# Output projection of the last batch: one PSUM bank per half row

### Which function is being tuned?

```python
q = rope(layernorm(x) @ Wq); k = rope(ctx @ Wk); v = ctx @ Wv
probs = softmax(q @ k.T / sqrt(32))
x1 = x + (probs @ v) @ Wo                 # output projection, residual
xn = layernorm(x1)
logits = xn @ gate.T; top 2 of 16 experts, weights w from the softmax
out = x1 + sum_e w_e * (silu(xn @ g_e.T) * (xn @ u_e.T)) @ d_e
```

### Which lines change?

The first half row of the last batch goes to `ps_o` as before. The other three go to banks of the two score buffers `ps_s`, which have two banks each: the second half row to the first bank of `ps_s[1]`, the third to the second bank of `ps_s[0]`, the fourth to the second bank of `ps_s[1]`. TensorE no longer waits for VectorE before these three, and VectorE reads each half row from its bank.

```diff
+        def out_bank(p, o):
+            if p == B - 1 and o:
+                return ps_s[o % 2][:, 2 * (o // 2):2 * (o // 2) + 2, :].rearrange("p r s -> p (r s)")
+            return ps_o[:]
...
-                    if part == 0 and i:
+                    if part == 0 and i and (p < B - 1 or o == 0):
                         pe.wait_ge(x1_done, p * OUTS + o)
...
-                            mm = pe.matmul(ps_o[:], a[p % 2][:, c, t * P:(t + 1) * P], w[:, c, h * (D // 2):(h + 1) * (D // 2)],
+                            mm = pe.matmul(out_bank(p, o), a[p % 2][:, c, t * P:(t + 1) * P], w[:, c, h * (D // 2):(h + 1) * (D // 2)],
...
-                    dve.tensor_tensor(x1[:, t, bass.ts(o % 2, D // 2)], ps_o[:], x[:, t, bass.ts(o % 2, D // 2)],
+                    dve.tensor_tensor(x1[:, t, bass.ts(o % 2, D // 2)], out_bank(p, o), x[:, t, bass.ts(o % 2, D // 2)],
```

### What did one profiled run look like?

How to read it: one execution, slowest core, us unless ns; L and a number is a source line. 1 busy time by engine, 2 the same in 40 slices (tenths; PEclk the granted TensorE clock), 3 DMA queues, 4 the chain that set the end, 5 groups by cost and what they waited for, 6 DMA issues and landing times. The chain is left out here.

```text
span 1174.7 us, 21658 instructions
## 1 busy us (share of the span) xinstructions
PE 1060.7 (90%) x7513; PEld 886.5 (75%) x7513; DVE 690.6 (59%) x1397; ACT 524.2 (45%) x1481; POOL 558.4 (48%) x774
## 2 busy tenths in 40 slices
PE   6997999999756999999999999987838999999995
PEld 5987778888545888888888888866626888888883
DVE  4686768663367688888888888845681222222221
ACT  4313122120167777777777777713332333333331
POOL 5441264353478666565666565610052444444442
PEclk9999999999879999999999999998957999999998
DMA  7843273537666847475755743168894888898885
GB/s 244 266 144 126 108 197 103 129 102 159 173 168 152 180 110 198 124 184 139 167 150 139 177 112 113 51 238 322 367 256 123 171 191 179 181 192 184 185 189 91
DMA packets 92286, 199.28 MB, mean 170 GB/s; under 512 B 8672, under 2 KB 50656, under 8 KB 90464
## 3 DMA queue, kind: packets, MB, share of 16 engines
q1 hardware_dynamic: 77888, 146.10, 43.9%
q0 software_dynamic: 13536, 49.29, 19.6%
q10 hardware_dynamic: 768, 2.62, 0.9%
HBM read 134.02 MB, written 63.96 MB: 169 GB/s over the span
## 5 line engine op out<-in xcount | busy, mean ns | idle before, releaser
L925 POOL TENSOR_SCALAR a_prob<-a_prob,a_inverse 128x256 f32<-128x256 f32 x512 | 238.6, 485 | 162.0 <-DVE a_inverse L937 162.0
L883 ACT ACTIVATE a_prob<-a_s,a_neg_max 128x256 f32<-128x256 f32 x512 | 235.6, 473 | 95.6 <-DVE a_neg_max L1009 94.6
L1009 DVE TENSOR_REDUCE a_neg_max<-a_s 128x4 f32<-128x1024 f32 x128 | 152.8, 1194 | 6.0 <-PE a_s L820 6.0
L1539 PE MATMUL e_g<-gu,e_x_t 128*128 x752 | 153.1, 358 | 2.2 <-ACT e_x_t L1584 2.2
L1539 PEld LDWEIGHTS e_g<-gu,e_x_t 128*128 128x128 f32 x752 | 141.0, 193 | 16.6 <-issue 16.1
L831 PE MATMUL a_t<-ident,a_prob 128*128 128x128 f32 x1024 | 135.5, 276 | 19.3 <-issue 10.1
L831 PEld LDWEIGHTS a_t<-ident,a_prob 128*128 128x128 f32 x1024 | 115.5, 142 | 24.8 <-issue 24.6
L1509 POOL DMA_INDIRECT out<-e_y,kept_token x47 | 74.5, 1585 | 104.6 <-DMA out<-e_y,kept_token 77.4
L861 PE MATMUL a_o<-a_w_hi,a_c_hi 128*128 128x512 f32 x256 | 112.0, 437 | 7.2 <-DVE a_x L957 7.2
L552 PE MATMUL q_q<-rounded,q_w_hi 128*128 128x512 f32 (+1 forms) x256 | 102.7, 401 | 2.8 <-DVE q_x_lo L588 2.8
L883 ACT ACTIVATION_READ_ACCUMULATOR a_prob<-a_s,a_neg_max 128x1 f32 x512 | 104.0, 203 | 0.0
(11 more groups left out here) (202 smaller groups left out, 1965.9 us busy)
## 6 DMA issues: line engine op xcount, KB each, us to landing
rounded<-q_scr SPq DMA_DIRECT2D x128, 256.0 KB, 5.9
gu<-gu SPq DMA_DIRECT2D x8, 1792.0 KB, 16.9
kv_raw<-ctx_t SPq DMA_DIRECT2D x16, 512.0 KB, 6.5
space<-x SPq DMA_DIRECT2D x16, 512.0 KB, 5.3
q_scr<-q_q_hi SPq DMA_DIRECT2D x32, 256.0 KB, 2.6
q_scr<-q_q_lo SPq DMA_DIRECT2D x32, 256.0 KB, 3.2
rounded<-k_scr SPq DMA_DIRECT2D x32, 256.0 KB, 8.2
a_x<-x SPq DMA_DIRECT2D x8, 1024.0 KB, 7.1
```

The costliest lines, as they stand in the source:

```text
L883: e = act.activation(prob[:, n % RING, r, :], ps_s[n % 2][:, r, :], ACT.Exp, bias=neg_max[:, n % RING, r:r + 1], accum_out=total[:, n % RI ...
L925: e = pool.tensor_scalar(prob[:, n % RING, r, :], prob[:, n % RING, r, :], inverse[:, n % RING, r:r + 1], 1.0, ALU.mult, ALU.mult)
L1009: dve.tensor_reduce(neg_max[:, n % RING, :], ps_s[n % 2][:], AX.X, ALU.max, negate=True).then_inc(max_done, 1)
L1539: mm = pe.matmul(ps_g[par][:].rearrange("p a b -> p (a b)"), x_t[par][:, k, :], gu[:, k, bass.ds(e * G, G)], start=k == 0, stop=k == KC - 1)
```

### How long did it take before?

| what | value |
|---|---|
| time, median of 3 runs | 1177.66 us (1174.59 to 1178.33) |
| profiled execution, its own time | 1176.43 us |
| its span | 1174.7 us |
| TensorE busy (PE) | 1060.7 us, 90% |
| VectorE busy (DVE) | 690.6 us, 59% |
| the residual reads at line 957 | 32, of 0.69 us |
| DMA share from 779 to 785 us, 785 to 792, 792 to 799 | 1.09, 0.95, 1.02 |
| granted TensorE clock from 792 to 799 us, 806 to 813, 813 to 820 | 1.00, 0.59, 1.00 |

### Did it help?

Change in run time: -0.26%.

| what | before | changed |
|---|---|---|
| time, median of 7 runs | 1177.57 us | 1173.90 us |
| ratio of the times | | 0.9974 (95%: 0.9963 to 0.9984) |
| profiled execution, its own time | 1176.43 us | 1175.90 us |
| its span | 1174.7 us | 1174.2 us |

A forecast was written before the change was run, and what follows sets the result against it. TensorE and VectorE taking turns on one bank was held to bound attention's end. Three turns, 3.4 us, with 0.1 us per slower restart made 3.6 us: 1177.7 - 3.6 = 1174.1 us, range 1170.9 to 1177.4 us (8 in 10).

The forecast's parts named there:

- The bound: End of attention: TensorE and VectorE take turns on one bank for four half rows; the end hangs on the last.
- The sum: Last batch's half rows: three turns make 3.4 us, with 0.1 us for each slower restart 3.6 us saved.
- The turns: TensorE's waits before the second, third and fourth half row: 1.49 us, then 0.94 us, and the third the same.
- each restart: TensorE's products after each wait between half rows: a slower restart, put at 0.1 us each.
- The late load of x: First turn: VectorE idle 1.03 us for the load of x before reading the bank, within the turn's 1.49 us.
- VectorE keeps up: Last batch's reads: only 0.49 us idle before the third; perhaps late for the third half row, but holding up no product.
- should move with it: After the last read (799.87 to about 796.3): layer norm, store, router's barrier (7.00 us wait), router and experts move too.
- path to a slower kernel: Attention's end: earlier transfers queue, last x1 store holds the barrier, gain lost; about 1181.5 us; slower by over 0.3%: 0.06.
- longer stretch of low clock: Router's start, in the path to a slower kernel: it begins with a longer stretch of low clock, for about 1181.5 us.
- the likely case: Whole kernel: the 3.6 us gain arrives, 1174.1 us expected, 8 chances in 10 for 1170.9 to 1177.4 us.

### Why the prediction came true in its time, and where a step of it missed

The main cause of the outcome: TensorE no longer waits for VectorE to read the shared bank before it starts the second, third and fourth half row of the last batch. That moved the last read forward by 3.8 us (from 26.66 to 22.84 us behind the read of the previous batch's last half row, and to 22.85 in a second trace). 1.3 us of it was given back at the end of the stage, and the kernel became 3.1 us faster (ratio 0.9974, interval 1.9 to 4.4 us); a repetition gave 0.9978.

- **The bound.** It was said that TensorE and VectorE take turns on one bank, and that the end hangs on the last half row. This held. With the other banks but all waits kept, the kernel took as long as before (ratio 1.0005, 0.9995 to 1.0015). The banks only allow the release; the release brings the time. The Trainium skill, "PSUM — Partial Sum Buffer", section "PSUM bank collisions raise a hardware error", has TensorE's writes and VectorE's reads guarded by bank (in the simple version of its rule), and lets a read run beside a matmul where the banks differ. The trace agrees: VectorE read the first half row's bank at 783.38 while products for the second ran at 0.23 us each.
- **The sum.** The turns were put at 1.49, 0.94 and 0.94 us, and 0.1 us was added for each restart, in a sum of 3.6 us. These terms make 3.7 us. A half row without a restart took 5.21 us from its first start to its last in place of 5.35, so the restart is 0.14 us, and the sum is then 3.37 + 0.42 = 3.8 us, as measured. With the second half row alone on a bank of its own the shift was 1.56 us, so the other two turns gave 1.1 us each.
- **The late load of x.** The first turn's price depends on when x arrives, and it was read from a single trace. With all waits kept and x read 0.45 us later than in the trace of the kernel before, the last read came 27.11 us behind the read of the previous batch's last half row. The changed kernel's trace had x as late as that, so against an equal execution the release is worth 4.3 us there.
- **VectorE keeps up.** This held: its third read started directly behind the layer norm at 793.77, and no product waited for it, since the fourth half row has another bank.
- **The step that failed** is that the store and the barrier "should move with it". The layer norm did. The barrier did not move fully: the router's first product stood 8.29 us behind the last read in place of 6.96 us (8.45 us in the second trace). The barrier also waits for the last x1 store, and that now landed 7.0 us after its issue, in place of 3.1 us. The prediction knew this hazard and put it into its path to a slower kernel, as a loss of the whole gain with a longer stretch of low clock; it was a part of the likely case, and cost 1.3 us. That longer stretch did not come: over the router's first 7 us the mean granted clock was 0.77, and 0.65 before. With only the wait for this store moved into the next stage, the router stood 6.85 us behind the last read and the ratio was 0.9957 (0.9943 to 0.9972). The same move in the kernel before the change brought nothing (0.9997, 0.9986 to 1.0008).
- **Why the store was late.** The DMA engines moved 430 GB/s in the stretch before it, as they had before the change (428), so the shorter row of products left less time for the same bytes. With one load of 1792 KB of expert weights moved out of the stretch, the store landed in 3.1 us and the barrier was on time. That kernel was still not faster than the changed one (ratio 0.9985), since the experts' first gathered rows then held TensorE up for 6.33 us in place of 4.31. That these rows came late because of the moved load is likely, and not shown. The Trainium skill, "DMA: Bandwidth & Descriptors", section "Queues, rings and completion order", says that each DMA engine takes the descriptors of a ring in order; SyncE issued both the load and the store behind it, and the 3.1 against 7.0 us agree with that.
- **The time.** 1174.1 us was forecast and 1173.9 us measured. That agreement is partly luck: 1.3 us of the forecast gain was lost at the barrier, which the sum did not have. The two traces show 3.8 - 1.3 = 2.5 us up to the router's start, under the forecast of 3.6 us, and the interval of the timing holds both. From the read of the previous batch's last half row to the router, three traces of kernels that keep the waits have 33.5, 33.6 and 34.1 us, and two of the changed kernel 31.1 and 31.3 us, so 2.2 to 2.9 us are saved there. Whether more is saved stays open; the times of either kernel spread over 3 to 4 us from run to run. A gain of over 0.3% had been held a little likelier (0.48) than one within it (0.46). The measured 0.26% lies within, and its interval (0.16 to 0.37%) reaches over that line.

### What carries over to other kernels?

Where a pipeline drains, look for buffers that its earlier phase has left free, and price the change by what each hand-over of the shared buffer costs in the trace. Then list everything that the next barrier waits for, with the spare time of each: here the last x1 store had landed 2.6 us before the issue of the last xn store was over; it then took 3.9 us longer to land, and came 1.3 us too late. Moving a transfer out of a stretch where the DMA engines are full need not pay: here the experts then started 2.2 us later as seen from the router. Moving the wait did pay, since nothing needed that store so early.

### What did the runs show of the hardware?

A store of 512 KB landed 3.1 us after its issue on engines with hardly any other work (172 GB/s in these 3.1 us, hardly more than the store itself). It took 7.0 to 7.3 us in three traces where it was issued while the engines still worked off earlier loads (in one of them they moved 393 GB/s in the 3 us after its issue). And the stages ahead of the change shift by some microseconds from one execution to the next, though the change touches none of their instructions: the read of the previous batch's last half row lay between 770.65 and 775.86 us in eight traces. A difference of 2 to 4 us is read from such a mark inside the trace, not from the span.
